# Two-layer cross-attention and expert network on one core: weight loads placed later, one key fill placed earlier

### What is the reference?

```python
x = x + _L0_xattn_ref(_layernorm(x), ctx, ctx, ...)   # queries from x, keys and values from the context
x = x + _L0_ffn_ref(_layernorm(x), ...)               # 8 experts, top 2: relu(x @ w1)^2 @ w2
x = x + _L1_xattn_ref(ctx, _layernorm(x), ...)        # cross-attention again, then a layer norm inside
x = x + _L1_ffn_ref(_layernorm(x), ...)               # see below

def _L1_ffn_ref(src, ...):
    q, k, v = ...                                     # k and v through two small projections
    q, k = _apply_rope(q, sin, cos), _apply_rope(k, sin, cos)
    attn = softmax(einsum('bhqd,bhkd->bhqk', q, k) / sqrt(8))
    x = _rmsnorm(src + (attn @ v) @ Wo, norm1_w)
    shared = _swiglu(x @ W_shared_in) @ W_shared_out
    h = _swiglu(x @ W1_shared)
    routed = sum(h @ W2_experts[e] * w[:, e:e + 1] for e in range(8))   # top 2 of one group
    return _rmsnorm(x + shared + routed, norm2_w)
```

### What does the change do?

Only the order of steps changes. ScalarE issues the two loads of f0 after exponentials of the first layer's batch 0 instead of beside the query copies at the start, trig behind wb, and the four pieces of f1 one by one after exponentials ST 1 1 0, ST 1 1 2, ST 1 1 5 and ST 2 0 0 instead of around the query copies of layer 1, batch 1. SyncE issues FILL k1 right after FILL k0. The relevant lines:

```diff
 ORDER = """
-    STAT n0 0, NORM n0 0, FILL c1, FILL c0, FILL k0, STAT n0 1, CKV 0, NORM n0 1, XT n0 0, QS 0 0, LOAD f0 0, XT n0 1,
-    QS 0 1, SMAX 0 0 0 0, SMAX 0 0 1 0, SMAX 0 0 2 0, LOAD trig 0, SMAX 0 0 3 0, MCH 0 0 0, SMAX 0 0 4 0, MTR 0 0 0,
-    LOAD f0 1, SMAX 0 0 5 0, SMAX 0 0 6 0, SMAX 0 0 7 0, MCH 0 0 1, SMAX 0 1 0 0, ST 0 0 0 0, MTR 0 0 1, SMAX 0 1 1 0,
+    STAT n0 0, NORM n0 0, FILL c1, FILL c0, FILL k0, FILL k1, STAT n0 1, CKV 0, NORM n0 1, XT n0 0, QS 0 0, XT n0 1,
+    QS 0 1, SMAX 0 0 0 0, SMAX 0 0 1 0, SMAX 0 0 2 0, SMAX 0 0 3 0, MCH 0 0 0, SMAX 0 0 4 0, MTR 0 0 0, SMAX 0 0 5 0,
+    SMAX 0 0 6 0, SMAX 0 0 7 0, MCH 0 0 1, SMAX 0 1 0 0, ST 0 0 0 0, MTR 0 0 1, SMAX 0 1 1 0, ST 0 0 1 0, LOAD f0 0,
+    SMAX 0 1 2 0, ST 0 0 2 0, SMAX 0 1 3 0, MCH 0 1 0, ST 0 0 3 0, LOAD f0 1, PV 0 0 0 0, OC 0 0 0, ST 0 0 4 0,
...
-    STAT n1 0, LOAD wb 0, PV 0 1 0 0, ST 0 1 3 0, OC 0 1 0, ST 0 1 4 0, ST 0 1 5 0, PV 0 1 1 0, NORM n1 0, XT n1 0,
+    STAT n1 0, LOAD wb 0, PV 0 1 0 0, ST 0 1 3 0, OC 0 1 0, LOAD trig 0, ST 0 1 4 0, ST 0 1 5 0, PV 0 1 1 0,
...
-    SMAX 2 0 1 0, LOAD f1 0, SMAX 2 0 1 1, SMAX 2 0 1 2, VP 0, SMAX 2 0 1 3, SMAX 1 1 0 0, SMAX 1 1 1 0, SMAX 1 1 2 0,
-    SMAX 1 1 3 0, SMAX 1 1 4 0, SMAX 1 1 5 0, SMAX 1 1 6 0, LOAD f1 1, FILL k1, SMAX 1 1 7 0, LOAD f1 2, MCH 1 1 0,
-    SMAX 2 0 2 0, MTR 1 1 0, LOAD f1 3, SMAX 2 0 2 1, SMAX 2 0 2 2, SMAX 2 0 2 3, SMAX 2 0 3 0, ST 1 1 0 0,
+    XT n2 1, QS 1 1, SMAX 2 0 1 0, SMAX 2 0 1 1, SMAX 2 0 1 2, VP 0, SMAX 2 0 1 3, SMAX 1 1 0 0, SMAX 1 1 1 0,
+    SMAX 1 1 2 0, SMAX 1 1 3 0, SMAX 1 1 4 0, SMAX 1 1 5 0, SMAX 1 1 6 0, SMAX 1 1 7 0, MCH 1 1 0, SMAX 2 0 2 0,
+    MTR 1 1 0, SMAX 2 0 2 1, SMAX 2 0 2 2, SMAX 2 0 2 3, SMAX 2 0 3 0, ST 1 1 0 0, LOAD f1 0, SMAX 2 0 3 1,
...
+    ST 1 1 2 0, LOAD f1 1, ST 1 1 3 0, ST 1 1 4 0, MTR 2 0 0, SMAX 2 0 4 3, SMAX 2 0 5 0, ST 1 1 5 0, LOAD f1 2,
+    OC 1 1 0, ST 1 1 6 0, SMAX 2 0 5 1, ST 1 1 7 0, PV 1 1 1 0, OC 1 1 1, ST 2 0 0 0, LOAD f1 3, OTR 1 1 0, OTR 1 1 1,
```

More of the change, by code:

```diff
@@ L52 @@
 ORDER = """
-    STAT n0 0, NORM n0 0, FILL c1, FILL c0, FILL k0, STAT n0 1, CKV 0, NORM n0 1, XT n0 0, QS 0 0, LOAD f0 0, XT n0 1,
-    QS 0 1, SMAX 0 0 0 0, SMAX 0 0 1 0, SMAX 0 0 2 0, LOAD trig 0, SMAX 0 0 3 0, MCH 0 0 0, SMAX 0 0 4 0, MTR 0 0 0,
-    LOAD f0 1, SMAX 0 0 5 0, SMAX 0 0 6 0, SMAX 0 0 7 0, MCH 0 0 1, SMAX 0 1 0 0, ST 0 0 0 0, MTR 0 0 1, SMAX 0 1 1 0,
-    ST 0 0 1 0, SMAX 0 1 2 0, ST 0 0 2 0, SMAX 0 1 3 0, MCH 0 1 0, ST 0 0 3 0, PV 0 0 0 0, OC 0 0 0, ST 0 0 4 0,
+    STAT n0 0, NORM n0 0, FILL c1, FILL c0, FILL k0, FILL k1, STAT n0 1, CKV 0, NORM n0 1, XT n0 0, QS 0 0, XT n0 1,
+    QS 0 1, SMAX 0 0 0 0, SMAX 0 0 1 0, SMAX 0 0 2 0, SMAX 0 0 3 0, MCH 0 0 0, SMAX 0 0 4 0, MTR 0 0 0, SMAX 0 0 5 0,
+    SMAX 0 0 6 0, SMAX 0 0 7 0, MCH 0 0 1, SMAX 0 1 0 0, ST 0 0 0 0, MTR 0 0 1, SMAX 0 1 1 0, ST 0 0 1 0, LOAD f0 0,
+    SMAX 0 1 2 0, ST 0 0 2 0, SMAX 0 1 3 0, MCH 0 1 0, ST 0 0 3 0, LOAD f0 1, PV 0 0 0 0, OC 0 0 0, ST 0 0 4 0,
     SMAX 0 1 4 0, MTR 0 1 0, ST 0 0 5 0, PV 0 0 1 0, OC 0 0 1, ST 0 0 6 0, SMAX 0 1 5 0, OTR 0 0 0, ST 0 0 7 0,
@@ L59 @@
     LOAD f0y 1, OTR 0 0 2, ST 0 1 0 0, OTR 0 0 3, XT z0 0, ST 0 1 1 0, ST 0 1 2 0, MCH 0 1 1, MTR 0 1 1, OP 0 0,
-    STAT n1 0, LOAD wb 0, PV 0 1 0 0, ST 0 1 3 0, OC 0 1 0, ST 0 1 4 0, ST 0 1 5 0, PV 0 1 1 0, NORM n1 0, XT n1 0,
-    OTR 0 1 0, ST 0 1 6 0, ST 0 1 7 0, ZQ 1, RT 0, FH 0 0, FH 0 1, FH 0 2, RTE 0, FH 0 3, FY 0 0, FH 0 4, FH 0 5,
-    OC 0 1 1, ZQ 0, FY 0 1, FH 0 6, FH 0 7, FY 0 2, FY 0 3, PV 0 1 2 0, STAT n2 0, OTR 0 1 1, OC 0 1 2, OTR 0 1 2,
-    NORM n2 0, PV 0 1 3 0, OC 0 1 3, OTR 0 1 3, CKV 1, XT n2 0, XT z0 1, QS 1 0, OP 0 1, KVW, STAT n1 1, NORM n1 1,
@@ L64 @@
[L64 to L68, removed]
@@ L69 @@
-    FY 1 3, STAT n2 1, SMAX 2 0 0 0, NORM n2 1, SMAX 2 0 0 1, SMAX 2 0 0 2, SMAX 2 0 0 3, XT n2 1, QS 1 1,
-    SMAX 2 0 1 0, LOAD f1 0, SMAX 2 0 1 1, SMAX 2 0 1 2, VP 0, SMAX 2 0 1 3, SMAX 1 1 0 0, SMAX 1 1 1 0, SMAX 1 1 2 0,
-    SMAX 1 1 3 0, SMAX 1 1 4 0, SMAX 1 1 5 0, SMAX 1 1 6 0, LOAD f1 1, FILL k1, SMAX 1 1 7 0, LOAD f1 2, MCH 1 1 0,
-    SMAX 2 0 2 0, MTR 1 1 0, LOAD f1 3, SMAX 2 0 2 1, SMAX 2 0 2 2, SMAX 2 0 2 3, SMAX 2 0 3 0, ST 1 1 0 0,
-    SMAX 2 0 3 1, SMAX 2 0 3 2, SMAX 2 0 3 3, ST 1 1 1 0, SMAX 2 0 4 0, SMAX 2 0 4 1, SMAX 2 0 4 2, MCH 2 0 0,
@@ new lines @@
+    NORM n1 0, XT n1 0, OTR 0 1 0, ST 0 1 6 0, ST 0 1 7 0, ZQ 1, RT 0, FH 0 0, FH 0 1, FH 0 2, RTE 0, FH 0 3, FY 0 0,
+    FH 0 4, FH 0 5, OC 0 1 1, ZQ 0, FY 0 1, FH 0 6, FH 0 7, FY 0 2, FY 0 3, PV 0 1 2 0, STAT n2 0, OTR 0 1 1,
+    OC 0 1 2, OTR 0 1 2, NORM n2 0, PV 0 1 3 0, OC 0 1 3, OTR 0 1 3, CKV 1, XT n2 0, XT z0 1, QS 1 0, OP 0 1, KVW,
+    STAT n1 1, NORM n1 1, SMAX 1 0 0 0, SMAX 1 0 1 0, SMAX 1 0 2 0, XT n1 1, SMAX 1 0 3 0, SMAX 1 0 4 0, SMAX 1 0 5 0,
+    SMAX 1 0 6 0, SMAX 1 0 7 0, MCH 1 0 0, FH 1 0, MTR 1 0 0, FH 1 1, RT 1, RTE 1, ST 1 0 0 0, ST 1 0 1 0, FY 1 0,
@@ new lines @@
+    ST 1 0 2 0, ST 1 0 3 0, PV 1 0 0 0, ST 1 0 4 0, OC 1 0 0, ST 1 0 5 0, ST 1 0 6 0, PV 1 0 1 0, OC 1 0 1,
+    ST 1 0 7 0, FH 1 2, PV 1 0 2 0, OTR 1 0 0, OC 1 0 2, OTR 1 0 1, FH 1 3, OTR 1 0 2, PV 1 0 3 0, FH 1 4, FH 1 5,
+    OC 1 0 3, OTR 1 0 3, Z1 0, STAT n3 0, NORM n3 0, FIN1 0, STAT n4 0, FY 1 1, FH 1 6, NORM n4 0, FY 1 2, XT n4 0,
+    QS 2 0, FH 1 7, KP 0, FY 1 3, STAT n2 1, SMAX 2 0 0 0, NORM n2 1, SMAX 2 0 0 1, SMAX 2 0 0 2, SMAX 2 0 0 3,
+    XT n2 1, QS 1 1, SMAX 2 0 1 0, SMAX 2 0 1 1, SMAX 2 0 1 2, VP 0, SMAX 2 0 1 3, SMAX 1 1 0 0, SMAX 1 1 1 0,
@@ new lines @@
+    SMAX 1 1 2 0, SMAX 1 1 3 0, SMAX 1 1 4 0, SMAX 1 1 5 0, SMAX 1 1 6 0, SMAX 1 1 7 0, MCH 1 1 0, SMAX 2 0 2 0,
+    MTR 1 1 0, SMAX 2 0 2 1, SMAX 2 0 2 2, SMAX 2 0 2 3, SMAX 2 0 3 0, ST 1 1 0 0, LOAD f1 0, SMAX 2 0 3 1,
+    SMAX 2 0 3 2, SMAX 2 0 3 3, ST 1 1 1 0, SMAX 2 0 4 0, SMAX 2 0 4 1, SMAX 2 0 4 2, MCH 2 0 0, PV 1 1 0 0,
+    ST 1 1 2 0, LOAD f1 1, ST 1 1 3 0, ST 1 1 4 0, MTR 2 0 0, SMAX 2 0 4 3, SMAX 2 0 5 0, ST 1 1 5 0, LOAD f1 2,
+    OC 1 1 0, ST 1 1 6 0, SMAX 2 0 5 1, ST 1 1 7 0, PV 1 1 1 0, OC 1 1 1, ST 2 0 0 0, LOAD f1 3, OTR 1 1 0, OTR 1 1 1,
@@ new lines @@
+    PV 1 1 2 0, OC 1 1 2, SMAX 2 0 5 2, SMAX 2 0 5 3, MCH 2 0 1, PV 1 1 3 0, OC 1 1 3, ST 2 0 1 0, ST 2 0 0 1,
+    ST 2 0 1 1, OTR 1 1 2, OTR 1 1 3, ST 2 0 0 2, MTR 2 0 1, PV 2 0 0 0, ST 2 0 1 2, ST 2 0 0 3, ST 2 0 1 3, Z1 1,
+    STAT n3 1, SMAX 2 0 6 0, PV 2 0 0 1, PV 2 0 0 2, NORM n3 1, ST 2 0 2 0, ST 2 0 3 0, SMAX 2 0 6 1, PV 2 0 0 3,
+    OC 2 0 0, SMAX 2 0 6 2, FIN1 1, STAT n4 1, ST 2 0 2 1, ST 2 0 3 1, ST 2 0 2 2, SMAX 2 0 6 3, PV 2 0 1 0,
+    PV 2 0 1 1, ST 2 0 3 2, NORM n4 1, SMAX 2 0 7 0, SMAX 2 0 7 1, XT n4 1, SMAX 2 0 7 2, KP 1, ST 2 0 2 3,
@@ new lines @@
+    PV 2 0 1 2, ST 2 0 3 3, ST 2 0 4 0, QS 2 1, ST 2 0 5 0, ST 2 0 4 1, OTR 2 0 0, ST 2 0 5 1, PV 2 0 1 3, OC 2 0 1,
+    ST 2 0 4 2, ST 2 0 5 2, SMAX 2 0 7 3, MCH 2 0 2, PV 2 0 2 0, PV 2 0 2 1, PV 2 0 2 2, MTR 2 0 2, OTR 2 0 1,
+    ST 2 0 4 3, SMAX 2 1 0 0, SMAX 2 1 0 1, ST 2 0 5 3, VP 1, SMAX 2 1 0 2, ST 2 0 6 0, SMAX 2 1 0 3, SMAX 2 1 1 0,
+    ST 2 0 7 0, SMAX 2 1 1 1, PV 2 0 2 3, ST 2 0 6 1, SMAX 2 1 1 2, OC 2 0 2, SMAX 2 1 1 3, MCH 2 1 0, ST 2 0 7 1,
+    ST 2 0 6 2, SMAX 2 1 2 0, ST 2 0 7 2, SMAX 2 1 2 1, MTR 2 1 0, SMAX 2 1 2 2, SMAX 2 1 2 3, PV 2 0 3 0, PV 2 0 3 1,
@@ L88 @@
+    ST 2 0 6 3, SMAX 2 1 3 0, PV 2 0 3 2, SMAX 2 1 3 1, ST 2 1 0 0, SMAX 2 1 3 2, ST 2 0 7 3, SMAX 2 1 3 3,
+    ST 2 1 1 0, SMAX 2 1 4 0, SMAX 2 1 4 1, ST 2 1 0 1, SMAX 2 1 4 2, PV 2 0 3 3, OC 2 0 3, ST 2 1 1 1, SMAX 2 1 4 3,
     SMAX 2 1 5 0, PV 2 1 0 0, ST 2 1 0 2, SMAX 2 1 5 1, SMAX 2 1 5 2, PV 2 1 0 1, ST 2 1 1 2, SMAX 2 1 5 3, MCH 2 1 1,
```

### Where does the old version spend its time?

How to read it: one execution, slowest core, us unless ns; L and a number is a source line. 1 busy time by engine, 2 the same in 40 slices (tenths; PEclk the granted TensorE clock), 3 DMA queues, 4 the chain that set the end, 5 groups by cost and what they waited for, 6 DMA issues and landing times.

```text
span 360.6 us, 5160 instructions
## 1 busy us (share of the span) xinstructions
PE 311.9 (87%) x1888; PEld 138.9 (39%) x1888; DVE 266.7 (74%) x710; ACT 161.7 (45%) x182; POOL 47.6 (13%) x38
## 2 busy tenths in 40 slices
PE   6638999999879899965499988998999989999990
PEld 2223445776437257621232122232223333454630
DVE  5737653338874789898499999989998723589795
ACT  5202878651206772201014477557466899202100
POOL 4200010001201921020005714000000100011001
PEclk9965999999969999999579999999999999999996
DMA  6680251000400000338300000240000000000001
GB/s 166 179 200 15 70 179 31 1 2 1 115 2 16 0 0 3 91 83 225 83 15 2 4 10 0 65 117 0 5 0 8 2 4 2 0 0 1 2 0 58
DMA packets 13656, 15.83 MB, mean 44 GB/s; under 512 B 3648, under 2 KB 11584, under 8 KB 13632
## 3 DMA queue, kind: packets, MB, share of 16 engines
q1 hardware_dynamic: 12048, 10.12, 10.8%
q10 hardware_dynamic: 1584, 5.38, 4.9%
HBM read 6.46 MB, written 0.52 MB: 19 GB/s over the span
## 4 chain that ended last, share of the span: by engine, by line
PE 39%; DVE 32%; issue 10%; DMA 7%; ACT 5%; SPq 5%; POOL 2%; POOLq 0%; DVEq 0%; ACTq 0%
PE pairs_ps L564 27%; DVE mx L1061 13%; DMA qT<-qpl 5%; PE out_ps L564 5%; SPq L433 4%; PE misc_ps L564 3%; DVE mx L1065 3%; ACT pT L861 3%; DVE oR L1110 1%; PE pairs_ps L733 1%; PE misc_ps L733 1%; DVE bn L958 1%; DMA qT<-mpl 1%; DVE pT L1103 1%; DVE Z L948 1%
## 5 line engine op out<-in xcount | busy, mean ns | idle before, releaser
L861 ACT ACTIVATE pT<-pairs_ps 128x1024 f32<-128x1024 f32 (+1 forms) x96 | 93.6, 1025 | 75.9 <-PE pairs_ps L564 75.5
L1061 DVE TENSOR_REDUCE mx<-pairs_ps 128x2 f32<-128x1024 f32 x64 | 74.3, 1213 | 1.8 <-PE pairs_ps L564 1.6
L564 PE MATMUL pairs_ps<-experts,hid 128*128 128x128 f32 (+1 forms) x352 | 62.0, 333 | 0.2 <-ACT pT L861 0.2
L564 PEld LDWEIGHTS pairs_ps<-experts,hid 128*128 128x128 f32 x352 | 45.3, 192 | 17.3 <-issue 16.7
L500 POOL TENSOR_TENSOR rstd<-var,consts 128x4 f32<-128x4 f32 x14 | 14.6, 1042 | 251.1 <-DVE var L968 128.9
L564 PE MATMUL pairs_ps<-XT,experts 128*128 128x512 f32 x96 | 46.1, 622 | 0.4 <-DVE mx L1065 0.4
L564 PE MATMUL misc_ps<-ones,zeros 128*128 128x512 bf16 x100 | 32.7, 415 | 3.3 <-POOL ones L552 2.5
L1065 DVE TENSOR_REDUCE mx<-pairs_ps 128x8 f32<-128x616 f32 x32 | 23.7, 794 | 14.0 <-PE pairs_ps L564 13.8
L564 PE MATMUL out_ps<-pT,V 128*9 128x512 f32 x256 | 32.3, 594 | 0.3 <-issue 0.3
L528 POOL TENSOR_SCALAR pT<-pT 77x1024 f32<-77x1024 f32 x8 | 23.3, 2930 | 49.4 <-ACT pT L861 49.4
L564 PE MATMUL pairs_ps<-ones,zeros 128*128 128x512 bf16 x94 | 27.0, 421 | 0.7 <-DVE identb L1297 0.5
(11 more groups left out here) (169 smaller groups left out, 314.5 us busy)
## 6 DMA issues: line engine op xcount, KB each, us to landing
qT<-qpl SPq DMA_DIRECT2D x36, 128.0 KB, 2.8
kT<-kpl SPq DMA_DIRECT2D x12, 128.0 KB, 2.5
experts<-in_f ACTq DMA_DIRECT2D x3, 417.0 KB, 4.8
experts<-in_f ACTq DMA_DIRECT2D x2, 514.0 KB, 5.4
experts<-in_f0y ACTq DMA_DIRECT2D x2, 512.0 KB, 5.0
wb<-in_wb ACTq DMA_DIRECT2D x1, 640.0 KB, 4.0
X<-in_x SPq DMA_DIRECT2D x2, 256.0 KB, 3.9
trig<-in_trig ACTq DMA_DIRECT2D x1, 512.0 KB, 5.1
```

The costliest lines, as they stand in the source:

```text
L564: return nc.tensor.matmul(out, lhsT, rhs, start=start, stop=stop)
L861: nc.scalar.activation(pT[n % PT_BUFS][0:rows_, 2 * (p % 2):2 * (p % 2) + 2, :], pair_ps(step)[0:rows_, :, :], ACT.Exp, scale=SCALE[layer] ...
L1061: V_.tensor_reduce(mx[k][:, t, :, i], ps[:, :, :], AX.X, ALU.max).then_inc(pairs.read_sem(step), 1)
```

### How long did it take before?

| what | value |
|---|---|
| time, median of 3 runs | 361.36 us (361.35 to 362.37) |
| the profiled execution's span | 360.6 us |
| TensorE (PE) busy | 311.9 us, 87% |
| VectorE (DVE) busy | 266.7 us, 74% |
| ScalarE (ACT) busy | 161.7 us, 45% |
| chain that ended last: DMA, SyncE's issuing | 7%, 5% |
| query copies (qT<-qpl), 36 of 128 KB | 2.8 us median to landing |
| loads f0 (2 of 514 KB), f0y (2 of 512), trig (512), f1 (4 of 417 to 418) | 5.4, 5.0, 5.1, 4.8 to 8.6 us to landing |

### Faster or slower?

Run time went down by 3.2%.

The changed kernel takes 350.72 us (median of 4 runs) against 361.87 us for the kernel before in the same session; the ratio is 0.9683, 95% interval 0.9652 to 0.9715, so 10.3 to 12.6 us faster. One of the changed kernel's four executions took 360.89 us at a mean granted clock of 0.954 (0.972 in the other three), and executions that lie so far above the fastest of their kernel are left out of every ratio here. The profiled executions have spans of 348.5 and 360.6 us, 12.1 us apart.

What follows compares the result with a forecast made beforehand. The prediction took a chain of dependent steps, TensorE and VectorE alternating as limit, with transfers at two places, as the bound. 361.4 - 8.8 (both waits) - 0.5 (clock) + 0.6 (costs) = 352.7 us, between 349.5 and 356.5.

Steps and rivals of the forecast that it cites:

- The mechanism: At two places the chain waits for a last query copy while loads fill the DMA engines; moving them shortens both waits, 8.8 us.
- the clock: Behind the second wait, where the clock stood at 0.50 for 6 us, a shorter pause may keep it higher: 0.5 us gained.
- the costs: Two early fills ahead of the first query copies and later loads beside the score maxima copies: 0.6 us lost for both.
- the first place: Wait for the last query copy at 16.07 us falls from 6.8 to 3.2 us: 3.6 us gained.
- the main step: At both places ScalarE's weight and table loads fill the DMA engines; without them each last copy lands in 2.5 to 3.5 us.
- Second place: Wait at 166.69 us: at most 8.6 - 2.5 = 6.1 us gained, counted as 5.2 for VectorE's remaining 1.96 us of work.
- The way it might have ended slower: Loads moved later hold up two score maxima copies on the path by 6 us each: 364 us; chance of slower 0.02.

### Why was the prediction right, and what was sized wrong?

The prediction was 352.7 us with a range of 349.5 to 356.5; the kernel measured 350.72 us, ratio 0.9683 to the kernel before (0.9652 to 0.9715). The mechanism was right. The two waits and the clock were sized too small and the costs too large, all to the same side, which makes the 2 us between forecast and measurement.

**The main cause.** Two transfers on the chain, each the last of six 128 KB copies that stack one batch's query planes, were held up by weight loads running beside them. The changed kernel issues these loads later, and the last query copy of the first place then takes 2.41 us to land instead of 6.79, while the second wait (8.56 us on the chain) is gone. With only the loads of the start moved (first experts and rotation tables), the first wait fell to 2.46 us, the second stayed at 8.36, and the ratio was 0.984 (0.976 to 0.992). With only the four pieces of the last layer's weights moved, the first stayed at 7.06 us, the second left the chain, and the ratio was 0.984 (0.979 to 0.990). Multiplied they give 0.968, the ratio of the whole.

**Loads on ScalarE's queue delay copies on SyncE's.** This was the main step and it held. In the kernel before, the DMA engines were full at both places (share 1.06 at 275 GB/s, and 0.94 at 250 GB/s) and the same 128 KB copies that land in about 2.1 us elsewhere took up to 6.9 and 8.6 us. The Trainium skill says in "DMA: Bandwidth & Descriptors", section "Issuing engines are not separate DMA queues", that transfers started by different engines run on the same 16 DMA engines and interleave. The traces agree: 512 KB put back beside the copies, from ScalarE's queue, made SyncE's last copy 2.45 us later (one execution). No run here issued the loads from another engine.

**First place, forecast 3.6 us.** The prediction took the last copy to land after 3.2 us. It landed after 2.41, which makes 4.4 us: undersized by 0.8 us. No backlog was left to allow for, since 2.41 us lies within the 1.8 to 2.5 us of a quiet stretch.

**Second place, forecast 5.2 us.** The prediction took 8.6 - 2.5 = 6.1 us as the most and went down to 5.2 because VectorE had 1.96 us of work left after 168 us. That step is no subtraction (6.1 - 1.96 is 4.1), and it was not needed: that work was over by 170 us, ahead of the 5.83 us in which VectorE stood idle before its first maxima, and all of that idle time went. From the query copies to the maxima copy of that batch the profile shows 6.2 us less, so the term was undersized by 1.0 us.

**The clock, forecast 0.5 us.** The prediction looked for it behind the second wait and put the clock behind the first at nothing, without a reason. At the second place the shorter wait explains 5.8 to 6.1 of the 6.2 us, which leaves 0.1 to 0.4 us for all else. The larger part came at the first. Behind that wait the granted clock had been 0.50 (1.2 of 2.4 GHz) after 6.6 us in which TensorE did almost nothing. In the changed kernel it was 0.84 over the same 7 us, and the stretch from the first maxima to the last maxima copy of layer 0 took 22.9 us instead of 24.6, 1.7 us less. When the wait was left in place and filled with 28 products of zeros, the clock stayed at 1.00 and the same stretch took 22.5 us, so the clock can account for that number. But it is not a gain to rely on: with only the last layer's weights moved, and the first wait still 7.06 us long, the clock was 1.00 in 30 to 36 us by itself (0.64 in the kernel before), and that stretch took 23.0 us. And the kernel with the products of zeros in both waits did not become faster in time (ratio 1.002, 0.999 to 1.006), since its second place gained nothing and the rest lost 1.1 us. How much of the 11 us is due to the clock behind the first wait is therefore only bounded, at most about 2 us.

**The costs, forecast 0.6 us.** The profiled execution shows the first query copy 0.57 us later, which looks like the price of the early fill, but need not be. With the fill alone moved, that moment came 0.4 us earlier than in the kernel before, and in three kernels whose instructions agree up to there, none with the early fill, it lies between 12.52 and 13.49 us. The fill alone measured 0.997 (0.993 to 1.001). Of the loads issued later, the copies of maxima felt little: one took 4.3 us to land instead of 2.0 in the changed kernel, and it was not on the chain: it was in flight from 33.1 us, and TensorE was busy 7.99 of the 8 us from 30 to 38 with other work.

**The way it might have ended slower,** loads holding up two maxima copies on the path by 6 us each, did not happen in the profiled execution of the changed kernel. With the load of the rotation tables put back at its old place it did once, and smaller: a maxima copy lay 4.33 us on the chain beside the loads of the first experts.

The sum with measured terms, in the profiled executions: 4.53 us at the first place, 1.72 us behind it, 6.21 us at the second, 0.13 us after that, less 0.57 us at the start, which is within its scatter, is 12.02 us; the times give 10.3 to 12.6 us.

### What carries over to other kernels?

When a short copy on the critical path lands late, compare its time to landing with the same copy in a quiet stretch. The difference can be had back by moving bulk loads, also those of another engine's queue, out of the moments between the first issue and the landing of the last copy. A load issued 2 us before the copies cost 0.36 us here, not clear of the scatter; one of the same size issued among them cost 2.45 us (one execution each).

Size the gain by two bounds: the wait less the time that the copy takes in a quiet stretch, and the idle time of the engine that takes over the chain. At the first place they were 4.4 and 6.5 us and the gain was 4.5, at the second 6.1 and 5.8 us and the gain was 6.2. The full length of the waits, 6.8 and 8.6 us, was too much at both.

Do not read a moment's shift between two profiles as a cost of the change before other kernels with the same instructions up to there have shown how much it varies.

### What did the runs show of the hardware?

- A long stretch of steady work at half clock: with the load of the rotation tables put back, TensorE was busy 16.00 of 16 us and its granted clock stayed at 0.50 all along (36 to 52 us), after it had been busy 2.01 of the 4 us before. In the same window it was at 1.00 in the changed kernel (busy 15.62 us) and in the one before (15.31 us). What keeps it there is open, and it was seen in one execution.
- The low clock after a wait does not last the same time. After 6.6 us of idle TensorE it was 0.50 from 23 us until about 34 us in the kernel before; with only the last layer's weights moved and the same wait kept, it was 1.00 again from 29 us on.
- Two 128 KB copies issued on SyncE's queue right behind six critical ones did not delay these: none landed later than 2.6 us after issue, against 2.5 us without the two.
- The start of the program scatters: three kernels whose instructions agree up to the first query copy issued it at 12.89 us (the kernel before), 12.52 us (more products of zeros) and 13.49 us (only the last layer's weights moved).
